# Early copies of the first three attention tiles out of PSUM, and a new order of copies, norms and transposes, in a linear-attention and FFN layer

## The edit

For the first three tiles of stage B, DVE copies the attention from PSUM to the tile's place in `x1_b` as soon as the matmuls are done; the sum of squares and the residual then read that copy, and the next tile's matmuls wait for the copy instead of the residual. The copy of `xn2t` moves from ACT to DVE for the 16 tiles of the first sequence, ahead of the residual. On POOL the norm of x comes first in a slot of stage B, and the power for the residual ahead of the power for the second norm while tiles of x are still being normalized. On TensorE the transposes of the second sequence's x stand between the two halves of a tile's attention. On ACT, `square3` and the denominators' copy change places with others, and for the last tiles the transposes and the wait for the denominators move.

```diff
@@ -25,6 +25,8 @@
 FIRST_Q = 8
 FIRST_P = 16
 NSTAGE = 2 * NCH
+
+NCOPY = 3
 
 
 def k_tile(T):
@@ -175,7 +177,9 @@
         return PS_K if g >= NG - 10 and g % 2 else PS_H
 
     def ps_den(b):
-        return PS_A[0:16, 512:1024] if b == 0 else PS_H[0:16, 0:512]
+        if b == 0:
+            return PS_A[0:16, 512:1024]
+        return PS_H[0:16, 512:1024] if b >= 6 else PS_H[0:16, 0:512]
 
     def ps_turn(g):
 
@@ -229,10 +233,12 @@
         v_q = sem("dve_q_piece")
         v_p = sem("dve_p_piece")
         v_kv = sem("dve_kv_half")
+        v_t2 = sem("dve_xn2t")
         a_t2 = sem("act_xn2t")
         v_qf = sem("dve_qf")
         v_rd = sem("dve_rden")
         v_q2 = sem("dve_qf_scaled")
+        v_ac = sem("dve_attention_copied")
         v_x1 = sem("dve_x1")
         v_c4 = sem("dve_last_centred")
         v_yh = sem("dve_last_half")
@@ -270,6 +276,10 @@
         st.enter_context(nc.allow_non_contiguous_dma("broadcasts and small spreads"))
         block = st.enter_context(nc.Block())
 
+        def turned2(g):
+
+            return (v_t2, g + 1) if g < NT else (a_t2, g + 1 - NT)
+
         def xb_index(g):
 
             return NSTAGE + 2 + g
@@ -489,14 +499,18 @@
                     mean4()
                 for g in b_tiles(T - 1)[1:]:
                     norm3(g)
+                if T >= B0 and k_tile(T + 1) is not None:
+                    norm1(k_tile(T + 1))
+                if k_tile(T - 1) is not None:
+                    for g in b_tiles(T)[:1]:
+                        rstd2(g)
                 if b_tile(T - 3) is not None:
                     rstd4(s - 3)
-                for g in b_tiles(T)[:1]:
-                    rstd2(g)
+                if k_tile(T - 1) is None:
+                    for g in b_tiles(T)[:1]:
+                        rstd2(g)
                 if b_tile(T - 3) is not None and s - 3 < NG - 1:
                     shift4(s - 3)
-                if T >= B0 and k_tile(T + 1) is not None:
-                    norm1(k_tile(T + 1))
                 for g in b_tiles(T)[:1]:
                     norm3(g)
                 for g in b_tiles(T)[1:]:
@@ -530,7 +544,7 @@
                     if s == 1:
                         e.wait_ge(a_den, 2)
                     elif g == B0 + 6:
-                        e.wait_ge(a_t2, s - 1)
+                        e.wait_ge(v_t2, s - 1)
                 for c in range(NCH):
                     i = e.transpose(chunk(ps_turn(g), c), chunk(xn_b[g % 3], c), eye_b[:])
                 i.then_inc(p_t1, 1)
@@ -657,7 +671,8 @@
                            c == 0, c == NCH - 1)
                 r.then_inc(p_d, 1)
 
-            def attend(g):
+            def attend(g, u):
+
                 b, seq, t = g // 4, g // NT, g % NT
                 e.wait_ge(v_q2, 4 * b + 4)
                 if t == 0:
@@ -666,11 +681,15 @@
                     e.wait_ge(v_kv, NCH * (seq + 1))
                 if g > NT + 1:
                     e.wait_ge(v_x1, g - 1)
+                elif g > NCOPY:
+                    e.wait_ge(v_x1, g)
                 elif g:
-                    e.wait_ge(v_x1, g)
+                    e.wait_ge(v_ac, g)
                 if g > NT + 1:
-                    e.wait_ge(a_t2, g - 1)
+                    e.wait_ge(a_t2, g - 1 - NT)
                 for h in range(2):
+                    if h and u is not None:
+                        t1(u)
                     for c in range(NCH):
                         lo = c * 512 + t % 4 * 128
                         r = mm(ps_att(g)[:, h * 512:(h + 1) * 512], qf_b[b % 3][:, lo:lo + 128],
@@ -680,10 +699,10 @@
 
             def ffn_half(g, h, b, u):
                 if h == 0:
-                    e.wait_ge(a_t2, g + 1)
+                    e.wait_ge(*turned2(g))
                     if u is not None and u != B0 + 6:
                         e.wait_ge(a_xt, u + 1)
-                    if b is not None:
+                    if b is not None and b < 6:
                         e.wait_ge(a_den, b + 1)
                     if g == 0:
                         e.wait_ge(v_p, 2 * NCH)
@@ -694,7 +713,9 @@
                     else:
                         e.wait_ge(a_t, g)
                 elif g + 1 < NT:
-                    e.wait_ge(a_t2, g + 2)
+                    e.wait_ge(v_t2, g + 2)
+                elif b is not None and b >= 6:
+                    e.wait_ge(a_den, b + 1)
                 ps = ps_ffn(g)
                 for c in range(NCH):
                     r = mm(ps[:, h * 512:(h + 1) * 512], chunk(xn2t_b[g % 2], c),
@@ -710,7 +731,7 @@
                 if T < B0:
                     t1(T)
                 for g in b_tiles(T)[:1]:
-                    attend(g)
+                    attend(g, k_tile(T))
                 if b is not None and T >= B0:
                     den(b, s)
                 if FIRST_Q <= T < FIRST_Q + NCH:
@@ -721,8 +742,6 @@
                     kv_t(seq)
                 if kvs[0] is not None:
                     kv_piece(seq, kvs[0])
-                if T >= B0 and k_tile(T) is not None:
-                    t1(k_tile(T))
                 if steps:
                     q_step(steps[0])
                 if b_tile(T - 1) is not None and s - 1 < NT:
@@ -735,12 +754,14 @@
                     ffn_half(s - 2, 0, b, k_tile(T))
                 if kvs[1] is not None:
                     kv_piece(seq, kvs[1])
-                if b_tile(T - 1) is not None and s - 1 >= NT:
+                if b_tile(T - 1) is not None and NT <= s - 1 < NG - 1:
                     t2(s - 1)
                 if b_tile(T - 2) is not None:
                     ffn_half(s - 2, 1, b, k_tile(T))
+                if s - 1 == NG - 1:
+                    t2(s - 1)
                 for g in b_tiles(T)[1:]:
-                    attend(g)
+                    attend(g, None)
                 if kvs[2] is not None:
                     kv_piece(seq, kvs[2])
                 if T < B0:
@@ -780,6 +801,13 @@
                 e.scalar_tensor_tensor(kf_b[j][:], ex_b[j][:], 1.0, kf_b[j][:], ALU.min, ALU.add
                                        ).then_inc(v_kf, 1)
 
+            def xn2t(g):
+
+                e.wait_ge(p_t2, g + 1)
+                if g >= 2:
+                    e.wait_ge(p_h, g - 1)
+                e.tensor_copy(xn2t_b[g % 2][:], ps_turn2(g)).then_inc(v_t2, 1)
+
             def qf(i):
 
                 e.wait_ge(a_eq, i + 1)
@@ -832,13 +860,22 @@
                     e.tensor_tensor(chunk(qf_b[b % 3], p, D), chunk(qf_b[b % 3], p, D),
                                     chunk(rdbc_b, p, D), ALU.mult).then_inc(v_q2, 1)
 
+            def copy_a(g):
+
+                e.wait_ge(p_a, g + 1)
+                if g == 0:
+                    e.wait_ge(p_pp, 2 * NCH)
+                e.tensor_copy(x1_b[g], ps_att(g)[:]).then_inc(v_ac, 1)
+
             def resid(g):
                 e.wait_ge(p_a, g + 1)
                 wait_xb(e, xb_index(g))
                 e.wait_ge(g_r2, g + 1)
+                if g < NCOPY:
+                    e.wait_ge(v_ac, g + 1)
                 if g >= 5:
                     e.wait_ge(s_out[g % 5], 16 * (g // 5))
-                e.scalar_tensor_tensor(x1_b[g % 5], ps_att(g)[:], r2_s[g % 2][:],
+                e.scalar_tensor_tensor(x1_b[g % 5], x1_b[g] if g < NCOPY else ps_att(g)[:], r2_s[g % 2][:],
                                        xb_b[xb_index(g) % 3][:], ALU.mult, ALU.add
                                        ).then_inc(v_x1, 1)
 
@@ -883,6 +920,9 @@
                     stats1(k_tile(T + 1))
                 if T >= B0 and k_tile(T - 1) is not None:
                     kf(k_tile(T - 1))
+                for g in b_tiles(T):
+                    if g < NCOPY:
+                        copy_a(g)
                 b = den_at(T - 1)
                 if b is not None:
                     recip(b)
@@ -896,6 +936,8 @@
                     kv_out(seq, kvs[0])
                 if scale_at(T) is not None and scale_at(T)[1]:
                     scale_q(*scale_at(T))
+                if b_tile(T - 1) is not None and s - 1 < NT:
+                    xn2t(s - 1)
                 for g in b_tiles(T)[:1]:
                     resid(g)
                 if FIRST_Q <= T < FIRST_Q + NCH:
@@ -975,6 +1017,8 @@
                 e.wait_ge(p_t2, g + 1)
                 if g >= 2:
                     e.wait_ge(p_h, g - 1)
+                if g == NT:
+                    e.wait_ge(v_t2, NT)
                 e.activation(xn2t_b[g % 2][:], ps_turn2(g), AF.Copy).then_inc(a_t2, 1)
 
             def gram_t_out(seq):
@@ -1021,10 +1065,14 @@
 
             def square2(g):
                 j = g % 2
-                e.wait_ge(p_a, g + 1)
+                if g < NCOPY:
+                    e.wait_ge(v_ac, g + 1)
+                else:
+                    e.wait_ge(p_a, g + 1)
                 if g >= 2:
                     e.wait_ge(g_r2, g - 1)
-                e.activation(junk(), ps_att(g)[:], AF.Square, accum_out=ss_s[j][:, 0:1]
```

(16 more changed lines are left out.)

## What the kernel has to compute

```python
def attention(query, Wq, Wk, Wv, Wo):            # 16 heads of 64
    q, k, v = (per_head(query) @ W for W in (Wq, Wk, Wv))
    qf, kf = elu(q) + 1, elu(k) + 1
    kv = einsum('bhsd,bhse->bhde', kf, v)
    den = einsum('bhsd,bhd->bhs', qf, kf.sum(axis=2)) + 1e-6
    return heads_joined(qf @ kv / den) @ Wo

def ffn(x, weight, aux_weight1, aux_weight2, bias):
    return tanh(x @ weight @ aux_weight1 @ aux_weight2 + bias)

x = x + layernorm(attention(layernorm(x), Wq, Wk, Wv, Wo))
x = x + layernorm(ffn(layernorm(x), ...))
```

## Where the time went without the edit

| | before |
|---|---|
| device time, median of 3 runs | 513.39 us (513.37 to 513.61) |
| the profiled execution | 513.45 us, span 510.9 us |
| TensorE (PE) busy | 407.4 us, 80% |
| ACT busy | 363.9 us, 71% |
| POOL busy | 300.8 us, 59% |
| DVE busy | 273.6 us, 54% |
| DMA | mean 145 GB/s |

### Profiler output for the unedited kernel

One profiled execution on the slowest core, in us unless ns is written; L12 is line 12 of the kernel. 1 busy time (PEld: TensorE's weight loads), 2 busy tenths in 40 slices (PEclk: granted clock), 3 DMA queues, 4 the chain that ended last, 5 costly groups with the idle time before them and its releaser, 6 DMA issues.

```text
span 510.9 us, 10179 instructions; the slowest of 8 cores (507.0 to 511.2 us)
## 1 busy us (share of the span) xinstructions
PE 407.4 (80%) x2960; PEld 208.6 (41%) x3008; DVE 273.6 (54%) x327; ACT 363.9 (71%) x510; POOL 300.8 (59%) x489
## 2 busy tenths in 40 slices
PE   0444598988788859896887889998998998999962
PEld 0334455545444434442443444443443443444431
DVE  3354478988689453456643373564463545252323
ACT  1657667996788356687657878896887886766753
POOL 4666756873333355447766566466567575667653
PEclk9999999999999989999798999999999999999977
DMA  7999995551521346325322623453362643633203
GB/s 184 261 249 263 238 263 196 175 185 67 156 89 44 123 99 194 116 95 149 142 82 86 165 86 103 110 164 124 115 198 108 175 157 125 188 147 126 83 34 130
DMA packets 29877, 73.98 MB, mean 145 GB/s; under 512 B 4480, under 2 KB 12800, under 8 KB 29824
## 3 DMA queue, kind: packets, MB, share of 16 engines
q1 hardware_dynamic: 22848, 51.85, 32.0%
q10 hardware_dynamic: 4608, 16.78, 9.9%
q0 software_dynamic: 2368, 4.72, 6.3%
HBM read 60.88 MB, written 16.91 MB: 152 GB/s over the span
## 4 chain that ended last, share of the span: by engine, by line
PE 33%; issue 20%; ACT 14%; POOL 13%; DVE 9%; DMA 8%; ACTq 1%; POOLq 1%; DVEq 0%; SPq 0%
PE PS_H L508 14%; PE PS_A L508 8%; DMA first<-x 5%; POOL r_s L400 5%; PE PS_G L508 4%; DVE big_aq L841 4%; PE PS_K L508 3%; POOL ve_s L398 3%; DMA xb_b<-wt 3%; ACT exq_b L971 2%; DVE kf_b L780 2%; ACT junk_b L1027 2%; POOL big_aq L471 2%; ACT junk_b L1036 1%; POOL mb_s L466 1%
## 5 line engine op out<-in xcount | busy, mean ns | idle before, releaser
L508 PE MATMUL PS_H<-big_wt,xn2t_b 128*128 128x512 bf16 x425 | 106.3, 396 | 16.1 <-ACT xn2t_b L978 8.1
L400 POOL TENSOR_TENSOR r_s<-ve_s,pw_s 128x1 f32<-128x1 f32 x128 | 80.9, 632 | 19.6 <-POOL ve_s L398 0.9
L841 DVE SCALAR_TENSOR_TENSOR big_aq<-PS_A,r_s,xb_b 128x1024 f32<-128x1024 f32 x24 | 30.8, 1284 | 95.9 <-POOL r_s L400 95.9
L398 POOL TENSOR_SCALAR ve_s<-ss_s 128x1 f32<-128x1 f32 x96 | 26.1, 272 | 90.8 <-ACT junk_b L1036 44.7
L508 PEld LDWEIGHTS PS_H<-big_wt,xn2t_b 128*128 128x128 bf16 x432 | 42.0, 101 | 67.2 <-issue 28.2
L508 PE MATMUL PS_A<-big_a,qf_b 128*128 128x512 bf16 x244 | 58.4, 392 | 7.1 <-DVE big_aq L841 6.6
L1036 ACT ACTIVATE junk_b<-big_aq,nm_s 128x1024 bf16<-128x1024 f32 x32 | 36.8, 1151 | 33.4 <-DVE big_aq L841 33.3
L780 DVE SCALAR_TENSOR_TENSOR kf_b<-ex_b,kf_b 128x1024 bf16<-128x1024 bf16 x32 | 45.1, 1410 | 19.8 <-ACT ex_b L961 19.4
L788 DVE SCALAR_TENSOR_TENSOR qf_b<-exq_b,qf_b 128x1024 bf16<-128x1024 bf16 x32 | 44.4, 1387 | 10.5 <-ACT exq_b L971 10.4
L848 DVE SCALAR_TENSOR_TENSOR big_aq<-big_aq,r_s 128x1024 f32<-128x1024 f32 x31 | 39.6, 1278 | 17.9 <-POOL big_aq L442 17.9
L471 POOL TENSOR_SCALAR big_aq<-big_aq,r_s,mb_s 128x1024 bf16<-128x1024 f32 x32 | 42.2, 1320 | 7.8 <-POOL mb_s L466 7.1
(11 more groups left out here) (112 smaller groups left out, 775.9 us busy)
## 6 DMA issues: line engine op xcount, KB each, us to landing
first<-x ACTq DMA_DIRECT2D x32, 512.0 KB, 5.7
xb_b<-x SPq DMA_DIRECT2D x32, 512.0 KB, 3.6
y<-big_aq SPq DMA_DIRECT2D x31, 512.0 KB, 3.0
rdbc_b<-rden_scratch SPq DMA_DIRECT2D x16, 512.0 KB, 7.1
xb_b<-wt SPq DMA_DIRECT2D x8, 512.0 KB, 13.0
xb_b<-wo SPq DMA_DIRECT2D x8, 512.0 KB, 8.0
big_a<-a POOLq DMA_DIRECT2D x1, 2048.0 KB, 41.4
big_aq<-a POOLq DMA_DIRECT2D x1, 2048.0 KB, 74.1
```

What stands on the lines that cost most here:

```text
L398: small(e.tensor_scalar(ve, var, scale, float(EPS_LN), ALU.mult, ALU.add))
L400: return e.tensor_tensor(dst, ve, pw_s[:], ALU.pow)
L508: return e.matmul(out, lhsT, rhs, start=start, stop=stop, skip_group_check=True)
L841: e.scalar_tensor_tensor(x1_b[g % 5], ps_att(g)[:], r2_s[g % 2][:], xb_b[xb_index(g) % 3][:], ALU.mult, ALU.add).then_inc(v_x1, 1)
```

## Timing with the edit

Change in run time: -3.1%.

The kernel takes 497.75 us (median; the kernel before 513.5 us): a ratio of 0.9685, 95% interval 0.9665 to 0.9704, 16 us faster. Some executions run some per cent longer at a lower granted clock; the ratios and their intervals leave these out, the medians in us do not.

What follows compares the result with a forecast made beforehand. TensorE, which fills most of the kernel, was taken to stand still in the early attention tiles; gains of 7, 5 and 3 us make 15, less 2 for DVE's added work, from 513.5 us to a predicted 500 us, between 492 and 508.

Steps and rivals of the forecast that it cites:

- The largest term: First attention tiles of stage B: the early copy saves 5.5 us of idle time and about half of 3.2 us of slow matmuls, 7 us.
- a term of 5 us: Next four slots: transposes of x inside the attention and xn2t copies on DVE save 2.26 us each, 9 us, 5 taken.
- ACT and POOL close up behind: In those four slots, the reason given for taking only 5 us of the 9 us.
- the 2 us that were taken off for DVE's added work: Deduction for some 1.3 us more DVE work a slot, whose fixed order holds the copies ahead of the residual.
- POOL's order was put at 3 us: Norm of x first on POOL removes most of the 1.95 and 2.12 us in which transposes wait for POOL: 3 us.
- The rival: Norm first delays every residual, late x stops the attention: 1 us in some ten slots, 516 us; slower had chance 0.08.
- What was won early stayed: Claim that time won before the later, nearly gapless tiles stays won at the end; no separate size.

## Looking back

### Why the time was predicted right, and the reasons were not

The forecast was 500 us (492 to 508), the time 497.75 us. The direction and the size held; the sum behind them did not. That the total still came out within 3 us was luck: a term of 7 us that was worth nothing stood against terms that were priced too low.

**The main cause of the 16 us is three reorderings that work together: the norm of x first on POOL, the copies of xn2t on DVE, the transposes of x inside the attention.** Put on the kernel before one after the other they gave 2.2, 6.1 and 8.6 us, and the three alone reached a ratio of 0.9673 (0.9631 to 0.9715), where the whole change has 0.9685 (0.9665 to 0.9704).

**The largest term, 7 us for the early copy of the attention, was the step that failed: beside the other parts it is worth nothing.** With the copy alone undone the kernel took 496.46 us (ratio 0.9668, 0.9638 to 0.9698). The reading of the wait was right: before, the second tile's attention waited 2.73 us for the residual, and with the copy it does not. But that wait was one link of a tile's whole chain (sum of squares, power, residual, second norm, transposes of xn2), and TensorE's fixed program has those transposes right behind the next tile's attention. The copy takes 1.23 us in that chain. Against the kernel without it, the second tile's attention starts 1.1 us sooner, and the transposes behind it wait 2.97 us instead of 0.41; those of the second tile come 24.3 us after the start of stage B's attention with the copy and 24.2 us without.

**What shortened the start is the place of the transposes of x.** The prediction gave them about 1 us of waiting in some slots, part of a term of 5 us, by the wait that TensorE showed. Their worth lay on another engine: ACT's program has the copy of these transposes ahead of the sum of squares, so the sum of tile 0 started 7.1 us after the attention's start, though the attention took 3.6 us. With the transposes between the halves it starts after 4.5 us. The Trainium skill says in "PSUM — Partial Sum Buffer", section "Engine vs sequencer instructions", that ScalarE's queue is strict FIFO; the rows agree: without the move the sum starts 3.5 us after its matmuls have ended, directly behind a copy that itself waited 4.81 us for the transposes. Added last of the three, this move gave 8.6 us; taken out of the full change, it cost 2.7 us (499.81 us). Most of the difference lies at the start, where the early copy lifts the same wait: on top of POOL's order and the copies of xn2t, tiles 0 to 3 take 34.0 us with neither, 29.0 us with the transposes between the halves, 31.6 us in the full change without this move and 30.6 us in the full change. Another part lies between tiles 6 and 9, which no early copy reaches: the move gains some 3.5 us there on the two parts and some 1.5 us in the full change. ACT's new order may do part of the same work; it was not run alone.

**The copies of xn2t on DVE were mis-sized.** They were to carry about half of 5 us; undone alone they cost 5.3 us (502.42 us), and TensorE's waits for the copy are 5.0 us in all with it on ACT, 1.1 us with it on DVE. DVE does the copy in 0.69 us while it would wait for the residual's scale, as was forecast; that ACT and POOL close up behind took nothing off. Nor do these runs show the 2 us that were taken off for DVE's added work, though DVE was busy for 15.0 us more.

**POOL's order was put at 3 us; its worth depends on what stands around it.** Alone on the kernel before it gave 2.2 us, near the forecast. In the full change, putting the old order back cost 12.7 us (510.28 us). With it the transposes inside the attention stop the matmuls 13.7 us in all for a norm that comes too late. With the transposes put back behind the attention it was still worth 7.9 us. The rows of a slot show a reason: the old place puts the norm of x between a tile's residual and its second norm, the transposes of xn2 wait 2.90 us for that, and the residual of the next tile stands behind DVE's copy of xn2t, which ends that chain. There the norm also runs beside DVE's large operations and took 4.3 us (5.3 us in the kernel before) instead of 2.6. The Trainium skill has in "SBUF — State Buffer", section "Who interferes with whom", that a DVE instruction with two SBUF inputs contends with a GpSimd instruction that reads SBUF, and that the order of issue decides which of them blocks. The rows of the kernel before agree: a POOL step of 0.19 us that began inside such a DVE operation lasted 1.04 us and ended 0.06 us after it, while one that began inside a residual, one of whose two inputs lies in PSUM, took the 1.12 us that it takes elsewhere. One row does not fit by its recorded start: the norm's last step began 0.09 us ahead of the DVE operation and still took 2.23 us instead of 1.19.

**The rival was half right.** It said that the norm ahead of the power would hold back every residual and that a late tile of x would stop the attention, for 516 us. Both exist: with POOL's order alone on the kernel before, tiles 3 to 6 took 34.7 instead of 32.4 us, and in the full change the transposes stop the attention for 4.7 us in four tiles, though for tanh on ACT. But the norm ahead of the power is what prevents the worse ones, because POOL then has it done in time: the trace of the full change has no wait of the transposes inside the attention for POOL, the one with the old order 13.7 us.

**What was won early stayed.** Of some 16 us between tile 0 and the end, about 14 lie before tile 16, and the later tiles, which have few gaps, give none of it back: the tiles from 16 to 31 take 126.0 instead of 127.5 us, and the stretch from tile 31 to the end 30.0 to 30.2 us on every core, where five of the eight cores took 31.2 to 31.5 us before.

Three things stay open. The denominators' new places and the other moves for the last tiles were not run alone: the tiles from 16 to 31 take 125.6 to 126.1 us in every kernel that has them and 127.0 to 127.5 us in every one that has not. ACT's new order was not run alone either. And the norm first and the power first, the two halves of POOL's order, were not tried apart.

### What to carry to other kernels

In this kernel a wait that showed on the busy engine was worth nothing where something behind it in the same program waited for the same chain: follow one tile to the operation that closes its slot, and price what shortens the chain, not what lets its first operation start. Look in every in-order engine for an operation that is ready but stands behind one that is not; moving what the first one waits for can be worth more than the wait that shows on the busy engine. And parts of a reordering cannot be priced one by one from the old trace: undone singly and added singly, POOL's order was worth 12.7 and 2.2 us.

### What the runs showed of the hardware

A bf16 copy of 128x1024 out of PSUM took 0.62 to 0.69 us on DVE and 1.02 us on ACT; an f32 copy of that shape took 1.21 to 1.23 us on DVE. POOL's small steps (128x1, 0.19 and 0.55 us elsewhere) took 1.04 and 1.41 us when they began inside DVE operations of two SBUF inputs; a POOL step of 1.12 us inside a residual that reads PSUM was not stretched. It goes the other way too: in the changed kernel a DVE operation of two SBUF inputs that began 0.33 us after a POOL step of 1.19 us took 1.93 us instead of 1.23. With POOL's old order, behind waits of 2.4 to 4.3 us inside an attention tile, eight matmuls of 128x512 took 3.00 to 3.62 us instead of 1.89; behind the first of them the granted clock was 0.61 in a stretch of 3.9 us. Over the whole kernel the mean granted clock of TensorE was 0.970 before and 0.986 after.
